# The second layer norm's scale moved from the rows to the exponential, in a decoder layer on one core

## The chip, the cores and the metric

The kernel runs on one core of one Trainium2 chip. The metric is the device time of one execution in microseconds (us), the median of several runs. DVE is VectorE, ACT is ScalarE, POOL is GpSimd, PE is TensorE's matmul, PEld its weight load, SP is SyncE.

## The reference, cut to what matters

64 sequences (batch entries) of 128 tokens with 128 features. Three sublayers follow each other, each with a layer norm ahead and a residual sum behind it. The edited part is the second:

```python
x = x + _L0_attn_ref(_layernorm(x), ...)          # recurrence over the tokens
x = x + _L0_xattn_ref(_layernorm(x), ctx, mask, map_W, map_b)
x = x + _L0_ffn_ref(_layernorm(x), w_router, w_block)

def _L0_xattn_ref(passage, question, q_mask, map_W, map_b):
    scores = einsum('bph,bqh->bpq', passage, question)
    mask = q_mask[:, None, :]
    a = softmax(scores * mask, axis=-1) * mask
    alpha = a / (sum(a, axis=-1, keepdims=True) + 1e-13)
    out = einsum('bpq,bqh->bph', alpha, question)
    return relu(einsum('bph,oh->bpo', out, map_W) + map_b)
```

There are 120 context rows (`question`) for each sequence. The layer norm is `(x - mean) / sqrt(var + 1e-5)` for each token, without learned factors. The third sublayer picks 96 of the 128 tokens by a router score and puts a GELU in their place.

## The kernel before, in words

The 64 sequences are worked on in 16 groups of four (`J = 4`). Tokens lie on the partitions, so a group of x is 128x512 floats; `xs` holds all 16 groups. Most buffers have two slots (`U = 2`), and a group uses slot `group % 2`.

It is a software pipeline written out by hand. Each engine has its own program: `start()` for the warm-up, `step(s)` for one period, `finish()` for the closing stages. `step` is called for stages 2 to 5 as straight code and for stages 6 to 13 in a loop with two stages in its body. In stage `kk` the argument `lag` says which group is meant: `kk - lag`. The order of the calls in each engine's `step` is the order of execution on it; only semaphores tie the engines together. `wait_ge` waits for a count, `reusable` waits until the user of a slot two groups ago is done. In the loop the counts are computed from the loop's index.

What matters around the change, for one stage:

- DVE: attention scaled (`invert`, `scale_attended`), statistics of the coming group (`stats1`), sum into x of attention (L824, `sum_x2`) and of the recurrence (L816, `sum_x1`), maximum of the scores of the group before (L833), eight statistics (L773), eight aggregates (L795), then four Newton steps for 1/sqrt(var) of all three layer norms at once (L732, L736, L738 writes `rstd`, L740 writes `shift` and signals `norm_ready`), and the scan of the recurrence (L748).
- ACT: copies of turned tiles from PSUM (L543), the first layer norm (L575, with `scale=rstd` and `bias=shift`), exponentials of the scores (L553), gate copy (L560), logarithm and exponential for the first guess of 1/sqrt(var) (L531, L533), the third layer norm (L575).
- POOL: map bias added to the attention (L446), `kept` (L454), a small column copy (L437), the context times its mask (L426), then the second layer norm in two instructions: mean subtracted (`centre2`, L404), and times `rstd` (`norm2`, L414).
- PE: attention product (L1130), output product of the recurrence (L1069, L1072), `xn2` and `xn3` turned by four transposes each (L1044), scores (L1096), mapped context (L1084), `xn1` turned, feed-forward product (L1112), probabilities and context turned, input product (L1058, then L1059 for its bias).

The second layer norm has no copy on ACT: POOL makes `xn2`, PE turns it, ACT copies it to `xn2T`, and PE multiplies that with the masked and turned context to scores in PSUM (`s_view`). DVE takes each token's negated maximum over the 120 context rows, and ACT computes the exponential of scores plus that column, one instruction for each of the four sequences.

Of the kernel before, what the change touches and what calls it, by code (L numbers as in the profile page):

```python
# [28 lines left out]
ALU = mybir.AluOpType  # L29
ACT = mybir.ActivationFunctionType  # L30
AX_X = mybir.AxisListType.X

P = 128
J = 4
U = 2
# [6 lines left out]
def decoder_layer(nc: bass.Bass, x, ctx, mask, w_in, b_in, a, b, w_out, b_out, map_W, map_b, w_router, w_block, out):  # L42
    B, S, D = x.shape
# [16 lines left out]
    with ExitStack() as stack:  # L60
        def sb(name, shape, dt=F32):
            return stack.enter_context(nc.sbuf_tensor(name, shape, dt))
# [4 lines left out]
        def sem(name):  # L67
            return stack.enter_context(nc.semaphore(name))
# [34 lines left out]
        xn2 = sb("xn2", [P, U, J, D])  # L103
        xn2T = sb("xn2T", [P, U, J, S])
        probs = sb("probs", [P, U, J, Q])
# [11 lines left out]
        rstd = sb("rstd", [P, U, 3 * J])  # L117
        shift = sb("shift", [P, U, 3 * J])
        negmax = sb("negmax", [P, U, J])
        inv = sb("inv", [P, U, J])  # L120


# [16 lines left out]
        s_view = s_ps[:, 0:J * Q].rearrange("p (j q) -> p j q", j=J)  # L139
# [38 lines left out]
        norm_ready = sem("norm_ready")  # L178
# [10 lines left out]
        maskedT_ready = sem("maskedT_ready")  # L189
        mapped_done = sem("mapped_done")  # L190
        mapped_ready = sem("mapped_ready")
        xn2_centred = sem("xn2_centred")
        xn2_ready = sem("xn2_ready")
        xn2_turned = sem("xn2_turned")
        xn2T_ready = sem("xn2T_ready")
# [1 line left out]
        max_ready = sem("max_ready")  # L197
# [60 lines left out]
        f1, f2, f3, f4 = (Step(kk, 0) for kk in range(FIRST, FIRST + 4))  # L258
        s1, s2, s3, s4, s5 = (Step(kk, 0) for kk in range(LOOP1, LAST + 1))


        LN1, LN2, LN3 = 0, J, 2 * J
# [6 lines left out]
        def sets(s, lag, each=1):  # L269

            return s.upto(lag, each) - FIRST * each

        def reusable(eng, s, lag, signal):

            if s.looped or s.kk - lag >= U:
                eng.wait_ge(signal, s.upto(lag + U))
# [99 lines left out]
        def _(pool):  # L376
# [20 lines left out]
            def centre2(s, lag):  # L397

                if not s.has(lag):
                    return  # L400
                g, p = s.group(lag), s.slot(lag)
                pool.wait_ge(stats_2, s.upto(lag))
                reusable(pool, s, lag, xn2_turned)
                nc.gpsimd.tensor_tensor(xn2[:, p], xs[:, g], mv[:, p, LN2:LN2 + J, 0].unsqueeze(2).broadcast_to([P, J, D]),  # L404
                                        ALU.subtract).then_inc(xn2_centred, 1)

            def norm2(s, lag):

                if not s.has(lag):
                    return  # L410
                p = s.slot(lag)
                pool.wait_ge(norm_ready, sets(s, lag))
                pool.wait_ge(xn2_centred, s.upto(lag))
                nc.gpsimd.tensor_tensor(xn2[:, p], xn2[:, p], rstd[:, p, LN2:LN2 + J].unsqueeze(2).broadcast_to([P, J, D]),  # L414
                                        ALU.mult).then_inc(xn2_ready, 1)

            def mask_context(s, lag):
                if not s.has(lag):
                    return
                g, p = s.group(lag), s.slot(lag)  # L420
                mask_cols = maskT[:].rearrange("q (g j) -> q g j", j=J)[:, g]
                if not s.looped and s.kk == lag:
                    pool.wait_ge(mask_copied, 1)
                pool.wait_ge(c_loaded[p], s.landed(lag))
                reusable(pool, s, lag, masked_turned)
                nc.gpsimd.tensor_tensor(c_masked[:, p], c_in[:, p], mask_cols.unsqueeze(2).broadcast_to([Q, J, D]),  # L426
                                        ALU.mult).then_inc(masked_ready, 1)

            def sum_column(s, lag):

                if not s.has(lag):
                    return
                if not s.looped and s.kk == lag:
                    pool.wait_ge(mask_copied, 2)
                tiny_cols = mask_tiny[:].rearrange("q (g j) -> q g j", j=J)[:, s.group(lag)]
                reusable(pool, s, lag, att_done)
                nc.gpsimd.tensor_copy(c_mapped[:, s.slot(lag), :, D], tiny_cols).then_inc(den_ready, 1)  # L437
# [19 lines left out]
            def sum_up(pair):  # L457
                pool.wait_ge(gelu_ready, pair + 1)
                add_stream(nc.gpsimd, pair).then_inc(summed, 1)

            def start():
                mask_context(f2, -1)
                sum_column(f3, 0)
                mask_context(f3, -1)
                centre2(f3, 0)
                norm2(f3, 0)
                sum_column(f4, 0)
                mask_context(f4, -1)
                centre2(f4, 0)
                norm2(f4, 0)  # L470

            def step(s):
                add_map_b(s, 2)
                keep(s, 3)
                sum_column(s, 0)
                mask_context(s, -1)
                centre2(s, 0)
                norm2(s, 0)

            def finish():  # L480
                add_map_b(s1, 2)
                keep(s1, 3)
                mask_context(s1, -1)
                sum_column(s1, 0)
                centre2(s1, 0)
                norm2(s1, 0)
                add_map_b(s2, 2)
                keep(s2, 3)
                sum_column(s2, 0)
                centre2(s2, 0)  # L490
                norm2(s2, 0)
                add_map_b(s3, 2)
                keep(s3, 3)
                add_map_b(s4, 2)
                keep(s4, 3)
                keep(s5, 3)
                sum_up(0)
                sum_up(2)
                sum_up(4)
                sum_up(6)  # L500
# [3 lines left out]
        def _(act):  # L504
# [41 lines left out]
            def exponentials(s, lag):  # L546
                if not s.has(lag):
                    return
                p = s.slot(lag)
                act.wait_ge(max_ready, s.upto(lag))  # L550
                reusable(act, s, lag, probs_turned)
                for j in range(J):
                    last = nc.scalar.activation(probs[:, p, j], s_view[:, j], ACT.Exp, bias=negmax[:, p, j:j + 1])  # L553
                last.then_inc(probs_ready, 1)

            def copy_gate(s, lag):
# [121 lines left out]
        def _(dve):  # L678
# [122 lines left out]

            def aggregate2(s, lag):
                if s.has(lag):
                    reusable(dve, s, lag, xn2_centred)
                    aggregate(s, lag, LN2, bn2_done, stats_2)

            def aggregate3(s, lag):
# [19 lines left out]
            def maximum(s, lag):  # L827

                if not s.has(lag):
                    return  # L830
                dve.wait_ge(scores_done, s.upto(lag))
                reusable(dve, s, lag, probs_ready)
                nc.vector.tensor_reduce(negmax[:, s.slot(lag)], s_view, AX_X, ALU.max, negate=True).then_inc(max_ready, 1)  # L833

            def gather(part):
                lo, hi = PARTS[part]
# [403 lines left out]
```

## Time and profile before

| | us |
|---|---|
| median of 3 runs | 226.7 |
| lowest and highest run | 225.03 and 227.16 |
| span of the profiled execution | 224.2 |

The span reaches from the first to the last instruction on the core. The profiled execution's own time is not listed apart from its span; what lies around the span is taken as the 2.5 us up to the median. An instruction's row in the trace gives its start and its duration in us from the span's start; `x4` stands for four of the kind merged in one row, whose duration is then that of all four together; in brackets stands the idle time of the engine ahead of it and who ended it. The granted clock (PEclk) is given as a share of 2.4 GHz.

### The profile page before, as it was taken

What the parts mean: (1) busy time and instruction counts of PE and PEld (TensorE: products, weight loads), DVE (VectorE), ACT (ScalarE), POOL (GpSimd) and SP (SyncE); (2) the same over time, 40 slices, a digit from 0 to 9 for tenths busy, and PEclk for the clock granted to TensorE, in tenths of its full rate; (3) what the DMA queues carried; (4) which work ended last, traced back from release to release, by engine and by line L of the source; (5) the groups of instructions that cost most, each with busy time, mean ns of one, the idle gap of its engine ahead of it and who ended that gap; (6) DMA issues with size and microseconds to landing.
All of it is one profiled execution on the core that took longest, in us unless ns stands there. A gap on an engine that the chain in (4) does not pass through costs nothing. (4 is left out here: it accounts for less than half of the span.)

```text
span 224.2 us, 4093 instructions
## 1 busy us (share of the span) xinstructions
PE 157.3 (70%) x1032; PEld 123.3 (55%) x1032; DVE 177.2 (79%) x621; ACT 144.9 (65%) x357; POOL 113.8 (51%) x115
## 2 busy tenths in 40 slices
PE   0468887898988898898988988898885935320000
PEld 0327656677675767677675857676674824220000
DVE  2885869889898989889898989787876376299992
ACT  2543556888869678888879687789656462991000
POOL 5501335757483755757484746657473404498000
PEclk9999999999999999999999999999996695555555
DMA  4842122130303031120303030000000000005576
GB/s 109 196 108 63 52 42 67 25 94 1 91 1 94 4 88 40 55 77 13 91 0 91 0 91 21 22 0 0 0 0 3 0 3 0 0 0 182 156 224 187
DMA packets 25951, 12.84 MB, mean 57 GB/s; under 512 B 1225, under 2 KB 25938, under 8 KB 25938
## 3 DMA queue, kind: packets, MB, share of 16 engines
q1 hardware_dynamic: 25650, 12.62, 20.8%
q10 hardware_dynamic: 288, 0.07, 0.2%
q8 instruction: 5, 0.08, 0.1%
q14 instruction: 8, 0.07, 0.1%
HBM read 8.49 MB, written 4.19 MB: 57 GB/s over the span
## 5 line engine op out<-in xcount | busy, mean ns | idle before, releaser
L575 ACT ACTIVATE xn<-xs,shift,rstd 128x128 f32<-128x128 f32 (+1 forms) x128 | 52.5, 486 | 2.4 <-DVE shift L740 2.3
L773 DVE BATCH_NORM_STATS2 bn<-xs 128x6 f32<-128x128 f32 (+1 forms) x192 | 40.1, 275 | 3.5 <-DMA xs<-in_x 3.3
L404 POOL TENSOR_TENSOR xn<-xs,mv 128x512 f32<-128x512 f32 x16 | 16.7, 1043 | 48.1 <-DVE mv L795 48.1
L1044 PE MATMUL tr<-ident,xn 128*128 128x128 f32 x192 | 30.1, 294 | 5.9 <-ACT xn L575 3.7
L446 POOL TENSOR_TENSOR att<-att,mapb_all 128x512 f32<-128x512 f32 x16 | 20.3, 1270 | 21.3 <-DVE att L766 21.3
L824 DVE SCALAR_TENSOR_TENSOR xs<-att,xs 128x512 f32<-128x512 f32 (+1 forms) x16 | 24.9, 1556 | 6.5 <-POOL att L446 6.5
L1044 PEld LDWEIGHTS tr<-ident,xn 128*128 128x128 f32 x192 | 22.9, 149 | 10.0 <-ACT xn L575 6.7
L553 ACT ACTIVATE probs<-s_ps,negmax 128x120 f32<-128x120 f32 x64 | 17.9, 362 | 15.5 <-DVE negmax L833 15.5
L414 POOL TENSOR_TENSOR xn<-xn,rstd 128x512 f32<-128x512 f32 x16 | 16.7, 1041 | 13.0 <-DVE shift L740 13.0
L1072 PE MATMUL o_ps<-w_outT,yT 128*128 128x128 f32 x128 | 19.1, 295 | 5.6 <-DVE yT L748 5.6
L454 POOL TENSOR_TENSOR kept<-xs,xn 128x512 f32<-128x512 f32 (+1 forms) x16 | 20.4, 1272 | 5.0 <-ACT xn L575 5.0
L1072 PEld LDWEIGHTS o_ps<-w_outT,yT 128*128 128x128 f32 x128 | 16.6, 200 | 10.9 <-DVE yT L748 10.8
L1130 PEld LDWEIGHTS wide<-c_mapped,probsT 120*128 120x128 f32 x128 | 16.4, 199 | 10.7 <-issue 6.3
L1112 PE MATMUL wide<-block_in,xn3T 128*128 128x129 f32 x128 | 19.9, 305 | 2.4 <-ACT xn3T L543 2.4
L543 ACT ACTIVATE xn2T<-tr 128x512 f32<-128x512 f32 x16 | 9.6, 597 | 18.4 <-PE tr L1044 18.3
L1130 PE MATMUL wide<-c_mapped,probsT 120*128 120x129 f32 x128 | 19.1, 294 | 2.4 <-ACT gate L560 2.4
L732 DVE SCALAR_TENSOR_TENSOR refining<-guessed 128x12 f32<-128x12 f32 (+2 forms) x20 | 7.9, 393 | 16.4 <-ACT guessed L533 16.4
L1096 PE MATMUL s_ps<-c_maskedT,xn2T 128*128 128x120 f32 x128 | 18.1, 285 | 3.4 <-ACT xn2T L543 3.4
L1112 PEld LDWEIGHTS wide<-block_in,xn3T 128*128 128x128 f32 x128 | 18.1, 218 | 3.2 <-ACT xn3T L543 3.2
L748 DVE TENSOR_TENSOR_SCAN yT<-decay_row,h_ps 128x512 f32<-128x512 f32 x16 | 19.4, 1213 | 0.1
L1096 PEld LDWEIGHTS s_ps<-c_maskedT,xn2T 128*128 128x128 f32 x128 | 15.5, 191 | 6.5 <-ACT xn2T L543 6.5
L426 POOL TENSOR_TENSOR c_masked<-c_in,maskT 120x512 f32<-120x512 f32 x16 | 17.8, 1115 | 1.9 <-DVE maskT L710 1.0
(93 smaller groups left out, 308.6 us busy)
## 6 DMA issues: line engine op xcount, KB each, us to landing
xs<-in_x SPq DMA_DIRECT2D x16, 256.0 KB, 3.4
out<-gate SPq DMA_DIRECT2D x8, 512.0 KB, 3.3
c_in<-in_ctx SPq DMA_DIRECT2D x16, 240.0 KB, 3.3
w_nat<-in_L_attn_w_in ACTq DMA_DIRECT2D x1, 64.0 KB, 2.8
w_nat<-in_L_attn_w_out SPq DMA_DIRECT2D x1, 64.0 KB, 3.6
w_nat<-in_L_xattn_map_W SPq DMA_DIRECT2D x1, 64.0 KB, 3.4
mapb_all<-in_L_xattn_map_b SPq DMA_DIRECT2D x1, 64.0 KB, 3.6
block_in<-in_L_ffn_w_block SPq DMA_DIRECT2D x1, 64.0 KB, 2.9
```

The source lines that it names most:

```text
L446: nc.gpsimd.tensor_tensor(att[:, p], att[:, p], mapb_all[:].unsqueeze(1).broadcast_to([P, J, D]), ALU.add).then_inc(att_ready, 1)
L454: nc.gpsimd.tensor_tensor(kept[:, s.group(lag)], xs[:, s.group(lag)], xn3[:, s.slot(lag)], ALU.add).then_inc(kept_ready, 1)
L553: last = nc.scalar.activation(probs[:, p, j], s_view[:, j], ACT.Exp, bias=negmax[:, p, j:j + 1])
L575: last = nc.scalar.activation(dst[:, p, j], xs[:, g, j], ACT.Identity, bias=shift[:, p, c:c + 1], scale=rstd[:, p, c:c + 1])
L748: nc.vector.tensor_tensor_scan(yT[:, s.slot(lag)].rearrange("p j t -> p (j t)"), decay_row[:].rearrange("p j t -> p (j t)"), h_ps[:].rearr ...
L773: last = nc.vector.bn_stats(bn[:, s.slot(lag), first + j], xs[:, s.group(lag), j])
L824: nc.vector.scalar_tensor_tensor(flat, att[:, s.slot(lag)].rearrange("p j d -> p (j d)"), 0.0, flat, ALU.max, ALU.add).then_inc(x2_ready, 1)
L1044: last = nc.tensor.transpose(dst[0:cols_, j * rows:(j + 1) * rows], src[0:rows, s.slot(lag), j], ident[0:rows, 0:rows])
L1072: last = nc.tensor.matmul(o_ps[:, j], yT[:, s.slot(lag), j], w_outT[:], start=False, stop=(j == J - 1))
L1096: last = nc.tensor.matmul(s_view[:, j], xn2T[:, s.slot(lag), j], c_maskedT[:, s.slot(lag), j], start=True, stop=True)
L1112: last = nc.tensor.matmul(wide_view[:, j // 2, j % 2], xn3T[:, s.slot(lag), j], block_in[:], start=True, stop=True)
L1130: last = nc.tensor.matmul(wide_view[:, j // 2, j % 2], probsT[:, s.slot(lag), j], c_mapped[:, s.slot(lag), j], start=True, stop=True)
```

## The change

POOL's second instruction of the layer norm is left out, so that `xn2`, `xn2T` and the scores are those of the centred rows without their scale. As the scale is one positive number for each token, which is a partition of the scores, the exponential takes it as its `scale` column. Its bias must then be the negated maximum times the scale: DVE computes it in a new instruction of 128x4 elements behind the reduction. The new column `negpeak` holds the unscaled negated maximum. The semaphore `xn2_centred` is dropped, and `xn2_ready` takes its place; `norm2` is no longer called in POOL's `start`, `step` and `finish`. DVE's new instruction waits for the reduction (`peak_ready`) and for `rstd` (`norm_ready`).

```diff
             def centre2(s, lag):
                 nc.gpsimd.tensor_tensor(xn2[:, p], xs[:, g], mv[:, p, LN2:LN2 + J, 0].unsqueeze(2).broadcast_to([P, J, D]),
-                                        ALU.subtract).then_inc(xn2_centred, 1)
-
-            def norm2(s, lag):
-
-                if not s.has(lag):
-                    return
-                p = s.slot(lag)
-                pool.wait_ge(norm_ready, sets(s, lag))
-                pool.wait_ge(xn2_centred, s.upto(lag))
-                nc.gpsimd.tensor_tensor(xn2[:, p], xn2[:, p], rstd[:, p, LN2:LN2 + J].unsqueeze(2).broadcast_to([P, J, D]),
-                                        ALU.mult).then_inc(xn2_ready, 1)
+                                        ALU.subtract).then_inc(xn2_ready, 1)
...
                 for j in range(J):
-                    last = nc.scalar.activation(probs[:, p, j], s_view[:, j], ACT.Exp, bias=negmax[:, p, j:j + 1])
+                    last = nc.scalar.activation(probs[:, p, j], s_view[:, j], ACT.Exp, bias=negmax[:, p, j:j + 1],
+                                                scale=rstd[:, p, LN2 + j:LN2 + j + 1])
                 last.then_inc(probs_ready, 1)
...
             def aggregate2(s, lag):
                 if s.has(lag):
-                    reusable(dve, s, lag, xn2_centred)
+                    reusable(dve, s, lag, xn2_ready)
                     aggregate(s, lag, LN2, bn2_done, stats_2)
...
                 reusable(dve, s, lag, probs_ready)
-                nc.vector.tensor_reduce(negmax[:, s.slot(lag)], s_view, AX_X, ALU.max, negate=True).then_inc(max_ready, 1)
+                p = s.slot(lag)
+                nc.vector.tensor_reduce(negpeak[:, p], s_view, AX_X, ALU.max, negate=True).then_inc(peak_ready, 1)
+                dve.wait_ge(peak_ready, s.upto(lag))
+                dve.wait_ge(norm_ready, sets(s, lag))
+                nc.vector.tensor_tensor(negmax[:, p], negpeak[:, p], rstd[:, p, LN2:LN2 + J], ALU.mult).then_inc(max_ready, 1)
```

## Rows read from the trace of the kernel before

**Rows 1.** The page, part 1: busy us, share of the span, instructions.

```profile
PE 157.3 (70%) x1032; PEld 123.3 (55%) x1032; DVE 177.2 (79%) x621; ACT 144.9 (65%) x357; POOL 113.8 (51%) x115
```

**Rows 2.** Who waited for whom: us in total, times, longest us.

```profile
ACT probs L553 <- DVE negmax L833: 15.5, 16, 2.8
...
PE tr L1044 <- POOL xn L414: 2.1, 3, 1.1
```

**Rows 3.** Timeline of one looped stage: start, us, engine, line, operation, tiles.

```profile
107.21 0.64 DVE L833 TENSOR_REDUCE negmax<-s_ps 128x4 f32<-128x480 f32 x1
...
107.78 1.63 DVE L773 BATCH_NORM_STATS2 bn<-xs 128x6 f32 x8
107.89 1.12 ACT L553 ACTIVATE probs<-s_ps,negmax 128x120 f32<-128x120 f32 x4 [0.83 <-DVE negmax L833]
...
110.03 0.30 ACT L531 ACTIVATE log_var<-mv,eps_col 128x12 f32<-128x12 f32 x1
110.13 1.04 POOL L404 TENSOR_TENSOR xn<-xs,mv 128x512 f32<-128x512 f32 x1 [2.40 <-DVE mv L795]
...
110.61 0.59 DVE L732 SCALAR_TENSOR_TENSOR refining<-guessed 128x12 f32<-128x12 f32 x1 [0.66 <-ACT guessed L533]
110.94 0.38 PE L1059 MATMUL h_ps<-ones_bf,bias_parts 65*128 65x512 bf16 x1
...
111.65 0.17 DVE L740 SCALAR_TENSOR_TENSOR shift<-mv,rstd 128x12 f32<-128x12 f32 x1
111.74 1.21 DVE L748 TENSOR_TENSOR_SCAN yT<-decay_row,h_ps 128x512 f32<-128x512 f32 x1
111.90 1.04 POOL L414 TENSOR_TENSOR xn<-xn,rstd 128x512 f32<-128x512 f32 x1 [0.72 <-DVE shift L740]
111.95 1.65 ACT L575 ACTIVATE xn<-xs,shift,rstd 128x128 f32 x4
...
113.89 0.91 PEld L1044 LDWEIGHTS tr<-ident,xn 128*128 128x128 f32 x8
```

**Rows 4.** Groups by line and shape: count, busy us, mean ns, idle before.

```profile
L531 ACT ACTIVATE log_var<-mv,eps_col 128x12 f32<-128x12 f32 x12 | 3.7, 304 | 1.4 <-DVE mv L795 0.5
...
L533 ACT ACTIVATE guessed<-log_var 128x12 f32<-128x12 f32 x12 | 2.5, 212 | 0.4
...
L738 DVE SCALAR_TENSOR_TENSOR rstd<-refining,guessed 128x4 f32<-128x4 f32 x4 | 0.6, 162 | 0.1
```

**Rows 5.** Timeline of one stage ahead of the loop.

```profile
59.88 0.48 DVE L732 SCALAR_TENSOR_TENSOR refining<-guessed 128x12 f32<-128x12 f32 x1 [0.67 <-ACT guessed L533]
60.21 0.38 PE L1059 MATMUL h_ps<-ones_bf,bias_parts 65*128 65x512 bf16 x1
...
60.89 1.21 DVE L748 TENSOR_TENSOR_SCAN yT<-decay_row,h_ps 128x512 f32<-128x512 f32 x1
```

**Rows 6.** Timeline of the warm-up stages.

```profile
15.65 1.21 DVE L748 TENSOR_TENSOR_SCAN yT<-decay_row,h_ps 128x512 f32<-128x512 f32 x1
...
23.43 1.22 DVE L748 TENSOR_TENSOR_SCAN yT<-decay_row,h_ps 128x512 f32<-128x512 f32 x1
...
24.45 0.66 PE L1044 MATMUL tr<-ident,xn 128*128 128x128 f32 x4 [1.06 <-POOL xn L414]
...
25.17 1.05 PE L1072 MATMUL o_ps<-w_outT,yT 128*128 128x128 f32 x8
...
30.88 0.17 DVE L732 SCALAR_TENSOR_TENSOR refining<-guessed 128x8 f32<-128x8 f32 x1 [1.88 <-ACT guessed L533]
```

**Rows 7.** Timeline of closing stages; then one stretch (busy us by engine, PEclk).

```profile
161.75 0.29 DVE L732 SCALAR_TENSOR_TENSOR refining<-guessed 128x8 f32<-128x8 f32 x1 [0.86 <-ACT guessed L533]
...
172.06 0.17 DVE L732 SCALAR_TENSOR_TENSOR refining<-guessed 128x8 f32<-128x8 f32 x1 [1.02 <-ACT guessed L533]
...
178.29 0.66 DVE L833 TENSOR_REDUCE negmax<-s_ps 128x4 f32<-128x480 f32 x1 [1.81 <-PE s_ps L1096]
...
172.00:175.00 3.00, 2.22 (x11) 1.95 (x10) 0.67 (x4) 2.16 (x6) 1.12 (x2) 0.50 0.00 0
```

More of the change, by code:

```diff
@@ L119, in decoder_layer @@
         negmax = sb("negmax", [P, U, J])
+        negpeak = sb("negpeak", [P, U, J])
         inv = sb("inv", [P, U, J])
@@ L191, in decoder_layer @@
         mapped_ready = sem("mapped_ready")
-        xn2_centred = sem("xn2_centred")
+        peak_ready = sem("peak_ready")
         xn2_ready = sem("xn2_ready")
@@ L465, in start @@
                 centre2(f3, 0)
-                norm2(f3, 0)
                 sum_column(f4, 0)
@@ L469, in start @@
                 centre2(f4, 0)
-                norm2(f4, 0)
             def step(s):
@@ L477, in step @@
                 centre2(s, 0)
-                norm2(s, 0)
             def finish():
@@ L485, in finish @@
                 centre2(s1, 0)
-                norm2(s1, 0)
                 add_map_b(s2, 2)
@@ L490, in finish @@
                 centre2(s2, 0)
-                norm2(s2, 0)
                 add_map_b(s3, 2)
```

## The prediction

> **What bounds the kernel now.** I read the page's busy shares first, then the table of who waited for whom, then one period of the loop instruction by instruction, and last the stretches before and behind the loop. The shares only say that DVE is the fullest engine (79% of the span) and that POOL is half idle [rows 1]. The table of waits says what the edited instructions are worth: POOL's scaling of `xn2` (L414) held PE up 3 times in 16, for 2.1 us in all, while ACT waited 15.5 us, in all 16 groups, for the maximum that the change lengthens [rows 2]. So the removed work is rarely waited for and the added work always is.
>
> The loop's period shows why [rows 3]. It closes over DVE, ACT and POOL together. DVE finishes the maximum (L833) at 107.85. ACT starts the four exponentials at 107.89 and then works without a gap through the `xn1T` and gate copies to the logarithm (L531) at 110.03; its guess releases DVE's L732 at 110.61. DVE meanwhile has done its eight statistics and eight aggregates, and these release POOL's centring (L404) at 110.13. L732 should take 0.17 us like its neighbours and takes 0.59: it ends at 111.20, 0.03 behind the end of L404 (111.17). L732 reads two SBUF operands, and it is held while POOL runs. So ACT's guess has some 0.42 us of slack here, and what sets the end of L732 is DVE's aggregates plus POOL's centring. From L732 on DVE is a chain without slack (L736, L738, L740, scan, attention, sums, maximum) until the next L833. L414 runs from 111.90 to 112.94, beside the scan, and PE turns `xn2` only after the output product, at 113.89: it is off this cycle by about 0.9 us.
>
> **The change part by part.**
>
> *L414 removed, 16 x 1.04 us of POOL.* In the loop it gives back nothing: its consumer on PE stands behind the output product, which waits for the scan. What gave PE a wait: 1.06 us in the last warm-up stage [rows 6] and two waits of PE in the first two closing stages. In the warm-up stage PE turns `xn2` at 24.45, then the output product runs at 25.17, though its scan was over at 24.65 [rows 6]. With `xn2` ready earlier the product starts at about 24.69, 0.48 earlier; the sum into x, the scores and the maximum behind it come about 0.47 earlier. In the closing stages PE's earlier turn lets scores come earlier, but L833 stands on DVE behind the sums, which wait for POOL's two steps on the attention; the gain I take there is zero (bounds 0 and the remaining 1.0 us of the table).
>
> *A second DVE instruction behind the maximum, 16 times.* It has 128x4 elements and waits for the reduction before it. The nearest form on DVE (L738 on 128x4) takes 0.16 us [rows 4]. A waited-for successor leaves a gap: between the end of L732 and the start of L740 lie 0.45 us for two instructions of 0.17, so 0.03 to 0.04 for each of three gaps [rows 3]. The instruction behind it may again start early, as the statistics do now: they begin 0.07 before L833 ends, and the scan 0.08 before L740 ends [rows 3]. So 0.03 + 0.16 = 0.19 us on DVE, and 0.19 on ACT's start. It has two SBUF operands, so POOL could hold it. L404 follows 2.40 us of idle, so POOL has been free since 107.73, 0.12 before L833 ends, and it is not held (0.1 us if it were). Its other wait, on the scale, is for a value of the step before. Queued behind it on DVE are the statistics, hence the aggregates, POOL's centring and ACT's guess: nothing hides the 0.19. Bounds: 0.08 if the waited gap vanished and the overlap stayed, 0.30 if held by POOL too.
> The Trainium skill ("VectorE: DVE Perf Modes", section "The DRAIN you can't avoid") says that a semaphore between chained DVE instructions costs nothing extra, because the pipe drains anyway. By it the new instruction would cost only its own 0.08 us of start-to-start, and the sum would be about 1.8 us lower; the rows differ, since unwaited neighbours overlap by 0.07 and waited ones leave 0.03.
>
> *A per-token scale on 64 exponentials.* No exponential here has both a bias and a scale column. Lower bound: L531 differs from L533 in a bias column, 304 against 212 ns on the same 12 elements, 0.09 us for a column [rows 4]; four in a row 0.37. Upper bound: the normalisation (L575) has both columns and four take 1.65 us against 1.12 for the four exponentials [rows 3], 0.53, but it also has 8 columns more in each and reads SBUF. I take 0.37, the row that differs in the column alone.
>
> *How much of the 0.37 is hidden.* In a looped step two covers count. The guess first: ACT comes 0.19 + 0.37 later, POOL's centring 0.19 later; 0.42 covers 0.37. PE: the probabilities are turned, then the context, then the input product, whose last matmul (L1059) ends at 111.32, and the scan starts at 111.74 [rows 3]; less 0.03 of hand-over that leaves 0.38 of cover, again just enough. So a looped step costs 0.19 to 0.21; 8 of them 1.6 us. If the scale costs 0.53, 0.15 more each. In the four unlooped steps ahead the covers are thinner: L1059 ends at 60.59 and the scan starts at 60.89, 0.26 of cover, so 0.11 is exposed; the guess has 0.31 (L732 takes 0.48) [rows 5]. 4 x (0.19 + 0.11) = 1.2 us. In the last warm-up stage DVE waits 1.88 us for ACT's guess [rows 6], so everything counts: -0.47 + 0.19 + 0.37 = +0.1.
>
> *The closing stages.* In the first, L732 is held for only 0.12 (0.29 against 0.17) [rows 7]: 0.19 + 0.37 - 0.12 = 0.44. In the second L732 takes its plain 0.17 and has waited 1.02 for ACT; PE has waited for the exponentials, and through gate, attention, turns and scores it delays the last L833, which waits 1.81 for PE [rows 7]: 0.56 in full. In the third the chain runs from L833 over exponentials, guess, layer norm and GELU to the end: 0.56. Sum 1.6 us. Behind it the tail only shifts.
>
> **Sum:** 0.1 + 1.2 + 1.6 + 1.6 = 4.5 us on a span of 224.2, 228.7. The profiled span lies 2.5 us under the median of the runs (226.7) and 0.8 under the fastest; I add the difference to the median: 231.2. A measurement of this kernel tells about 1% (2.3 us) from no change.
>
> **The rivals.**
> 1. *Mostly absorbed (within 1%).* The new DVE instruction costs its lower bound, 0.08, and the scale hides in all but the three closing stages: 13 x 0.08 + 3 x 0.45 - 0.5 = 1.9 us, 228.6. For it: ACT and PE do idle before each exponential group. Against: the idle time lies before, not behind, the exponentials, and the waited gaps are plain in the rows. 15%.
> 2. *Not slower, even faster: POOL's removed instruction frees DVE.* The mechanism is the one that holds L732: a DVE instruction with two SBUF operands stands while POOL runs. If L414 slowed the scan beside it by even a third of its 1.04 us, 16 x 0.35 = 5.6 us would come back, with 0.5 from the start against 5.0 of added cost: 225.6; from 0.5 us a group on it would be faster by over 1%. Against: the scan takes 1.21 us beside L414 [rows 3], and 1.21 at 15.65 too, five us before POOL's first centring [rows 6]; it reads one of its operands from PSUM. 6%, most of it within 1%.
> The Trainium skill ("GPSIMD Engine Reference", section "Key points") says that GpSimd shares its SBUF interfaces with VectorE and contends with instructions that have two SBUF inputs. L732 agrees; by that rule less POOL work should help, but it helps only where L414 meets such an instruction, and I find none.
> 3. *Slower still.* The scale costs 0.53 (16 x 0.15 = 2.4 us more) or the longer idle stretches before the turned probabilities let TensorE's clock fall. At 172 to 175 us the granted clock was 0.50 (1.2 GHz), after PE had waited for exponentials [rows 7]; PE is busy for some 7 of the 10 us of a stage [rows 1], and matmuls there could take up to twice as long; I take 2 us for one such stage, an estimate. PE's idle time before the turned probabilities grows by 0.56 us in each step. Either gives about 234. 9%.
>
> **How the numbers follow.** Forecast 70%, rivals 15, 6 and 9. Predicted time 231.2. The range leaves out 2 in 10: 228.7 (the lower bounds of both new costs, with closing stages) to 233.8 (scale at 0.53). Faster by over 1%: the deep end of rival 2, 4%. Within 1%: rival 1, the rest of rival 2 and a little noise, 16%. Slower: 80%.
>
> **What the changed profile would show.** The new DVE instruction at 0.16 us, 0.03 behind L833; exponentials at about 0.45 us each, four in 1.45 to 1.55; L732's held part shrunk from 0.42 to near 0.02 in the loop; a loop period of 10.4 against 10.2; PE's warm-up wait of 1.06 gone; the closing stages 1.6 us longer. I am wrong if the scale column costs nothing on ACT, if the period does not grow, if something beside L414 (scan or aggregates) becomes shorter, or if TensorE's clock changes inside the loop.

## The result and the profile after

| | us |
|---|---|
| the kernel before, median of 4 runs | 226.31 (225.03 to 227.16) |
| the changed kernel, median of 4 runs | 231.56 (231.29 to 232.12) |
| ratio, 95% interval | 1.0247 [1.0197, 1.0296] |
| span of the profiled execution, before and after | 224.2 and 229.5 |

The change costs 5.2 us in the medians and 5.3 us in the two spans; 4.5 were forecast. The profile after puts the cost where the prediction's sum had it, except in the warm-up; how far the closing stages can be trusted is said at the end.

The page, part 1, of the changed kernel: POOL lost its 16.9 us, ACT gained 4.0 and DVE 1.0, and the kernel became slower [rows 1].

```profile
PE 156.3 (68%) x1032; PEld 124.5 (54%) x1032; DVE 178.2 (78%) x637; ACT 148.9 (65%) x357; POOL 96.9 (42%) x99
```

Who waited for whom, changed kernel. The three waits of PE for POOL's L414 are gone, and PE now waits 18.1 us for the exponentials, where it waited 9.3; ACT's wait for the maximum grew from 15.5 to 20.4 [rows 2].

```profile
ACT probs L539 <- DVE negmax L824: 20.4, 16, 3.3
...
PE tr L1035 <- ACT probs L539: 18.1, 16, 2.7
```

The same looped stage as in [rows 3], changed kernel. L821 is the reduction, L824 the product, L405 the centring, L719 the first Newton step, L735 the scan, L1050 the end of PE's input product.

```profile
109.86 0.64 DVE L821 TENSOR_REDUCE negpeak<-s_ps 128x4 f32<-128x480 f32 x1
...
110.54 0.16 DVE L824 TENSOR_TENSOR negmax<-negpeak,rstd 128x4 f32<-128x4 f32 x1
...
110.62 1.64 DVE L760 BATCH_NORM_STATS2 bn<-xs 128x6 f32 x8
110.74 1.48 ACT L539 ACTIVATE probs<-s_ps,negmax,rstd 128x120 f32<-128x120 f32 x4 [1.03 <-DVE negmax L824]
...
112.99 1.04 POOL L405 TENSOR_TENSOR xn<-xs,mv 128x512 f32<-128x512 f32 x1 [2.61 <-DVE mv L782]
...
113.66 0.40 DVE L719 SCALAR_TENSOR_TENSOR refining<-guessed 128x12 f32<-128x12 f32 x1 [0.86 <-ACT guessed L519]
...
114.15 0.38 PE L1050 MATMUL h_ps<-ones_bf,bias_parts 65*128 65x512 bf16 x1
...
114.59 1.21 DVE L735 TENSOR_TENSOR_SCAN yT<-decay_row,h_ps 128x512 f32<-128x512 f32 x1
```

Read it in four steps. The product starts 0.04 us behind the reduction, takes 0.16, and the statistics start 0.08 before its end: 0.76 from reduction to statistics, against 0.57 before, so 0.19. The four exponentials take 1.48 instead of 1.12. The first Newton step is held until 114.06 (L405 ends at 114.03), but starts so late that the held part has shrunk from 0.42 to 0.23 us. And PE's input product ends at 114.53, only 0.06 before the scan: in [rows 3] that distance was 0.42. The cover on PE is spent; of POOL's hold 0.23 us is left. The stage has grown by little more than the product: reduction to reduction is 10.39 us (109.86 to 120.25) against 10.19.

Where the reduction starts in each stage shows the whole account (starts in us, from the two traces):

| stage | before | after | later by | so this part costs | forecast |
|---|---|---|---|---|---|
| last of the warm-up | 27.15 | 27.44 | 0.29 | 0.29 | -0.47 |
| first ahead of the loop | 36.31 | 37.15 | 0.84 | 0.55 | 0.56 |
| first of the loop | 76.64 | 78.68 | 2.04 | 1.20 in four stages | 1.2 |
| first closing stage | 158.16 | 161.81 | 3.65 | 1.61 in eight stages | 1.6 |
| second closing stage | 168.22 | 172.32 | 4.10 | 0.45 | 0.44 |
| third closing stage | 178.29 | 182.94 | 4.65 | 0.55 | 0.56 |
| end of the span | 224.2 | 229.5 | 5.3 | 0.65 | 0.56 |

Groups by line and shape, changed kernel: the exponential with both columns has 449 ns, and the product has the 0.16 us of its neighbour in [rows 4].

```profile
L539 ACT ACTIVATE probs<-s_ps,negmax,rstd 128x120 f32<-128x120 f32 x64 | 23.6, 449 | 20.4 <-DVE negmax L824 20.4
...
L824 DVE TENSOR_TENSOR negmax<-negpeak,rstd 128x4 f32<-128x4 f32 x16 | 2.6, 163 | 0.5
```

### The profile page after: what moved, and what is told of

Same layout as the page of the kernel before. It is cut to its first block and busy times, and to the rows that moved or that the text cites. A ratio compares the mean times of both kernels' runs of the same rounds, so it can differ in the third digit from the quotient of the medians.

```text
span 229.5 us, 4085 instructions
## 1 busy us (share of the span) xinstructions
PE 156.3 (68%) x1032; PEld 124.5 (54%) x1032; DVE 178.2 (78%) x637; ACT 148.9 (65%) x357; POOL 96.9 (42%) x99
## 5 line engine op out<-in xcount | busy, mean ns | idle before, releaser
L405 POOL TENSOR_TENSOR xn<-xs,mv 128x512 f32<-128x512 f32 x16 | 16.7, 1042 | 53.7 <-DVE mv L782 53.7
L539 ACT ACTIVATE probs<-s_ps,negmax,rstd 128x120 f32<-128x120 f32 x64 | 23.6, 449 | 20.4 <-DVE negmax L824 20.4
L1035 PEld LDWEIGHTS tr<-ident,xn 128*128 128x128 f32 x192 | 23.5, 151 | 8.4 <-ACT xn L562 8.0
L1035 PE MATMUL tr<-ident,probs 128*120 128x128 f32 x64 | 10.4, 286 | 18.1 <-ACT probs L539 18.1
L1121 PEld LDWEIGHTS wide<-c_mapped,probsT 120*128 120x128 f32 x128 | 17.1, 199 | 8.6 <-issue 5.6
L719 DVE SCALAR_TENSOR_TENSOR refining<-guessed 128x12 f32<-128x12 f32 (+2 forms) x20 | 6.0, 299 | 20.0 <-ACT guessed L519 20.0
L1087 PE MATMUL s_ps<-c_maskedT,xn2T 128*128 128x120 f32 x128 | 18.9, 292 | 3.4 <-ACT xn2T L529 3.4
L1103 PE MATMUL wide<-block_in,xn3T 128*128 128x129 f32 x128 | 19.3, 300 | 2.4 <-ACT xn3T L529 2.4
L1087 PEld LDWEIGHTS s_ps<-c_maskedT,xn2T 128*128 128x128 f32 x128 | 16.2, 199 | 6.5 <-ACT xn2T L529 6.5
L1121 PE MATMUL wide<-c_mapped,probsT 120*128 120x129 f32 x128 | 18.0, 285 | 2.4 <-ACT gate L547 2.4
L735 DVE TENSOR_TENSOR_SCAN yT<-decay_row,h_ps 128x512 f32<-128x512 f32 x16 | 19.4, 1215 | 0.2
L1103 PEld LDWEIGHTS wide<-block_in,xn3T 128*128 128x128 f32 x128 | 17.4, 211 | 3.2 <-ACT xn3T L529 3.2
L417 POOL TENSOR_TENSOR c_masked<-c_in,maskT 120x512 f32<-120x512 f32 x16 | 17.7, 1105 | 2.0 <-DVE maskT L697 1.0
```

The lines of the kernel that those rows point to most:

```text
L735: nc.vector.tensor_tensor_scan(yT[:, s.slot(lag)].rearrange("p j t -> p (j t)"), decay_row[:].rearrange("p j t -> p (j t)"), h_ps[:].rearr ...
L1035: last = nc.tensor.transpose(dst[0:cols_, j * rows:(j + 1) * rows], src[0:rows, s.slot(lag), j], ident[0:rows, 0:rows])
L1087: last = nc.tensor.matmul(s_view[:, j], xn2T[:, s.slot(lag), j], c_maskedT[:, s.slot(lag), j], start=True, stop=True)
L1103: last = nc.tensor.matmul(wide_view[:, j // 2, j % 2], xn3T[:, s.slot(lag), j], block_in[:], start=True, stop=True)
L1121: last = nc.tensor.matmul(wide_view[:, j // 2, j % 2], probsT[:, s.slot(lag), j], c_mapped[:, s.slot(lag), j], start=True, stop=True)
```

## The experiments

Twelve runs follow, one of them the changed kernel once more. The ratio is always to the kernel before, run on the same chip beside them. "Period" is reduction to reduction, or scan to scan, in the loop.

### Each half alone, and neither

The product alone (here and below, lines of a diff are cut to the part that changes):

```diff
-ACT.Exp, bias=negmax[:, p, j:j + 1], scale=rstd[:, p, LN2 + j:LN2 + j + 1])
+ACT.Exp, bias=negpeak[:, p, j:j + 1])
```

> The changed kernel without the scale column on the exponentials: DVE still multiplies the negated maximum by the scale and ACT still waits for that product, but the exponential has only its bias column and that is the unscaled maximum. The second layer norm's scale is thereby left out of the result. My theory (each cost counts behind its own cover): the product costs 0.19 us in each of 16 stages, nothing hides it, and the warm-up gives back 0.47: +2.6 us on the kernel before. Rival (the product hides in DVE's wait for ACT's guess, and all of the loss is ACT's column): within 0.5 us of the kernel before. Second rival (the growth is one shared wait, so either half alone shows the whole): +4.5 or more.

Median 229.35 us, ratio 1.0133 [1.0083, 1.0184]: +3.0. Period 10.27 ahead of the loop (10.08 before) and 10.39 in it. The product costs its 0.19 in full, also without the column. The rival of a hidden product is out, and so is that of one shared wait.

The scale column alone (`maximum` signals `max_ready` itself, the product is out):

```diff
-nc.vector.tensor_tensor(negmax[:, p], negpeak[:, p], rstd[:, p, LN2:LN2 + J], ALU.mult).then_inc(max_ready, 1)
...
-ACT.Exp, bias=negmax[:, p, j:j + 1],
+ACT.Exp, bias=negpeak[:, p, j:j + 1],
```

> The changed kernel without DVE's product: the exponential keeps both columns, scale and bias, and the bias is the unscaled negated maximum, so the probabilities are off by a factor for each token (the maximum is not scaled). My theory: 0.36 us more for ACT's four exponentials (now measured: 1.48 against 1.12), of which 0.38 to 0.42 is covered in the looped stages (0 left), 0.26 in the four stages ahead of the loop (0.10 left each), 0.12 in the first closing stage and nothing in the last two and in the last warm-up stage: +1.8, less 0.47 of the warm-up, +1.3 us on the kernel before. Rival (no cover, the column counts 16 times): +5.3 us.

Median 228.37 us, ratio 1.0093 [1.0058, 1.0129]: +2.1, forecast +1.3; some 0.5 us of the difference is the warm-up, whose reduction at 27.20 is 0.05 later than before and not 0.47 earlier. Period 10.19 ahead of the loop (+0.11) and 10.19 in it (+0.00). The column is covered in the loop in full, and ahead of it as far as PE's cover of 0.26 reaches. A factor for each token cancels in the division by the sum, so this kernel computes the same softmax with one instruction less than the change; what it gives up is only that the shift is no longer the exact maximum.

In its loop the first Newton step shows part of POOL's hold being used, 0.39 us in place of the 0.51 to 0.59 of the kernel before, with the period unchanged:

```profile
100.79 1.04 POOL L405 TENSOR_TENSOR xn<-xs,mv 128x512 f32<-128x512 f32 x1 [2.40 <-DVE mv L782]
...
101.47 0.39 DVE L719 SCALAR_TENSOR_TENSOR refining<-guessed 128x12 f32<-128x12 f32 x1 [0.87 <-ACT guessed L519]
```

Neither, so that only L414 is gone:

```diff
-nc.vector.tensor_tensor(negmax[:, p], negpeak[:, p], rstd[:, p, LN2:LN2 + J], ALU.mult).then_inc(max_ready, 1)
...
-ACT.Exp, bias=negmax[:, p, j:j + 1], scale=rstd[:, p, LN2 + j:LN2 + j + 1])
+ACT.Exp, bias=negpeak[:, p, j:j + 1])
```

> Only the removal: POOL's L414 is gone, DVE has no product and the exponential has no scale column. The second layer norm's scale is left out of the result altogether. My theory: L414 was off the loop's cycle, so only the warm-up gains, 0.3 to 0.5 us: -0.4 us on the kernel before. Rival (POOL's 16 x 1.04 us stood in DVE's way): -3 us or more.

Median 225.88 us, ratio 0.9945 [0.9907, 0.9983]: -0.4 in the medians. Period 10.08 and 10.19, as before to 0.01 us. The 16.8 us of POOL were worth nothing in the loop. The interval of the ratio stands for -2.1 to -0.4 us, but no such gain is in the profile: from the first reduction to the last it takes 151.12 us against 151.14 before. From the first to the third scan this kernel takes 15.95 us against 15.92 before (16.06 to 32.01, 15.65 to 31.57), so in sum the 0.47 us forecast for the warm-up isn't there either. In its parts, 0.37 comes between the second and the third scan (7.77 against 8.14), and 0.40 is lost between the first and the second (8.18 against 7.78).

### What holds the first Newton step

The kernel before, POOL's centring behind the Newton steps:

```diff
 def centre2(s, lag):
-    pool.wait_ge(stats_2, s.upto(lag))
+    pool.wait_ge(norm_ready, sets(s, lag))
```

> The kernel before, with POOL's centring waiting for the Newton steps (norm_ready) instead of the aggregates, so that POOL is idle while DVE runs the first Newton step; nothing is left out. My theory (L732 is held by POOL's centring because both use two SBUF operands): L732 falls from 0.59 to 0.17 us in the loop, the stage becomes some 0.2 to 0.38 us shorter (PE's input product or POOL's later end of xn2 is what is late next), -2.5 to -4 us. Rival (L732 is slow for another reason, its wait for ACT): L732 keeps 0.5 us, time unchanged, or slower since xn2 is ready 0.5 us later in the closing stages.

Median 227.68 us, ratio 1.0071 [1.0037, 1.0105]: slower by 1.4 us, while -2.5 to -4 was expected. The mechanism of the hold was right. All twelve first Newton steps on 128x12 elements fall to 171 ns, from a mean of 528:

```profile
L732 DVE SCALAR_TENSOR_TENSOR refining<-guessed 128x12 f32<-128x12 f32 x12 | 2.1, 171 | 8.3 <-ACT guessed L533 8.3
```

So this instruction of DVE, which reads two SBUF operands, doesn't run beside POOL's, which does too: it stands until POOL's is over. The Trainium skill ("GPSIMD Engine Reference", section "Key points") names this contention; the trace agrees and gives its size here.

A larger hold of the same form stands in the loop of all these kernels, and no run touches it. The sum of the attention into x (L824 of the kernel before, two SBUF operands) takes 1.64 us where POOL's `kept` started first, and 0.69 at 34.96 us, where it starts ahead of POOL's mask. There the mask is what stands, 1.54 us instead of 1.04:

```profile
104.87 1.27 POOL L454 TENSOR_TENSOR kept<-xs,xn 128x512 f32 x1
105.05 1.64 DVE L824 SCALAR_TENSOR_TENSOR xs<-att,xs 128x512 f32 x1 [0.19 <-POOL att L446]
```

```profile
34.96 0.69 DVE L824 SCALAR_TENSOR_TENSOR xs<-att,xs 128x512 f32<-128x512 f32 x1 [0.19 <-POOL att L446]
35.02 1.54 POOL L426 TENSOR_TENSOR c_masked<-c_in,maskT 120x512 f32<-120x512 f32 x1
```

What it would be worth to move `kept` away from it is not shown.

In the run with the late centring the gain was eaten by what is late next. The timeline of its loop shows POOL without a gap from the centring to the attention's bias, which starts 0.39 us after the attention is there (114.88 + 0.69 = 115.57):

```profile
113.78 1.04 POOL L404 TENSOR_TENSOR xn<-xs,mv 128x512 f32<-128x512 f32 x1 [3.85 <-DVE shift L740]
...
114.88 0.69 DVE L766 TENSOR_TENSOR att<-wide,inv 128x512 f32<-128x512 f32 x1
114.96 1.04 POOL L414 TENSOR_TENSOR xn<-xn,rstd 128x512 f32<-128x512 f32 x1
...
115.96 1.27 POOL L446 TENSOR_TENSOR att<-att,mapb_all 128x512 f32<-128x512 f32 x1
```

Two stages take 20.34 us from scan to scan (103.38 to 123.72), a mean period of 10.17 against 10.19 before, and the warm-up loses 2.2 us (its third scan starts at 33.75 instead of 31.57), since the second layer norm there is on the path.

The same edit in the changed kernel, where POOL has only one instruction:

> The changed kernel with POOL's centring behind the Newton steps (norm_ready instead of stats_2); nothing is left out. My theory (the cover is used up: the input product ends 0.06 us before the scan starts, so PE is late next): the first Newton step falls from 0.40 to 0.17 us in the loop, but the period stays within 0.05 us of 10.39, time within 1 us of the changed kernel (231.3). Rival (DVE is the only bound): 0.23 us a stage, -3 us on the changed kernel.

Median 231.52 us, ratio 1.0242 [1.0209, 1.0275]. The first Newton step takes 0.17, the period is 10.38: PE's input product is late next, as forecast. In the loop of this kernel the hold costs nothing any more.

### The warm-up's missing gain

> The changed kernel once more, unaltered, for a second profile and more times. Theory (the 0.65 us by which the warm-up stages are late at the second scan come from the moment at which TensorE's matmuls become fast, which differs between executions): the second scan lies anywhere between 23.2 and 24.3 us, the stages behind it have the same lengths as in the first profile (10.38 ahead of the loop, 10.39 in it). Rival (the change itself delays the warm-up): the second scan at 24.0 to 24.2 again. Time 231.5 us, 5.2 above the kernel before.

Median 231.07 us, ratio 1.0215 [1.0177, 1.0253]. Periods 10.38 and 10.39 again. The second scan is at 23.74: inside the theory's range, and earlier than the rival's 24.0 to 24.2. Yet both say part of it. PE is what made the first profile late: the same four transposes take 1.06 us there and 0.60 here (0.60 to 1.06 in all the profiles), and the first Newton step behind them starts late and is hardly held. First profile:

```profile
20.51 1.06 PE L1035 MATMUL tr<-ident,xn 128*128 128x128 f32 x4
...
23.15 0.18 DVE L719 SCALAR_TENSOR_TENSOR refining<-guessed 128x8 f32<-128x8 f32 x1 [2.09 <-ACT guessed L519]
```

The granted clock is 1.00 from 10 us on in both, so why the transposes differ is not shown. But with PE in time the change still delays the second scan, by 0.41 us, and the timeline of this second profile shows why:

```profile
20.10 0.60 PE L1035 MATMUL tr<-ident,xn 128*128 128x128 f32 x4
...
21.02 1.04 POOL L405 TENSOR_TENSOR xn<-xs,mv 128x512 f32<-128x512 f32 x1 [10.31 <-DVE mv L782]
22.01 0.19 POOL L428 COPY c_mapped<-mask_tiny 120x4 f32<-120x4 f32 x1
22.16 1.04 POOL L417 TENSOR_TENSOR c_masked<-c_in,maskT 120x512 f32<-120x512 f32 x1
22.28 0.93 DVE L719 SCALAR_TENSOR_TENSOR refining<-guessed 128x8 f32<-128x8 f32 x1 [1.34 <-ACT guessed L519]
...
23.74 1.21 DVE L735 TENSOR_TENSOR_SCAN yT<-decay_row,h_ps 128x512 f32<-128x512 f32 x1
```

L414 used to wait for the Newton steps, and what is queued behind it on POOL waited with it. With L414 gone, the context mask (L417, two SBUF operands) of the next group starts at 22.16, runs to 23.20, and holds DVE's first Newton step to 23.21. From the first to the second scan it takes 8.19 us here, and 8.18 or 8.19 in the kernels with the product alone, with the column alone, with neither, and without the maximum (below, scale on the exponential). It takes 7.78 in the kernel before, and 7.60 to 7.69 where the centring waits for the Newton steps and PE is in time. In the four profiles where the transposes take 1.00 us or more it is 8.34 to 8.41, with L414 (one of them) or without. So the mask's early start costs 0.4 to 0.6 us where PE is in time, and where PE is that late it costs next to nothing: the two don't add, the later one counts. Either takes back what PE gains behind the second scan.

To put the old order back in the warm-up alone:

```diff
 def start():
     ...
     centre2(f3, 0)
+    pool.wait_ge(norm_ready, sets(f3, 0))
     sum_column(f4, 0)
     mask_context(f4, -1)
```

> The changed kernel, with one wait put back on POOL in the warm-up alone: the column copy and the context mask of the last warm-up stage stand behind the Newton steps, where the removed L414 used to keep them. Nothing is left out. Theory (in the warm-up the removal lets the mask, which has two SBUF operands, start during the first Newton step and hold it): that step takes 0.17 us again instead of 0.93 (0.18 and a late PE in the first profile), and from the first to the third scan it takes 16.1 us, as against 16.52 in the second profile of the changed kernel. Rival (the warm-up is late only because of TensorE's clock): 16.5 or more.

One execution, 232.18 us. The step takes 0.17 as expected, but the two scans are 8.40 apart and the first and third 16.74. In this execution, as in the first profile of the change (8.41 and 16.74), PE's four transposes in that stage took 1.06 us where the second profile has 0.60, and the input product, not DVE, set the second scan. By its number the rival stands. The run shows that the order of POOL's work makes no difference when PE is late (8.40 with the wait, 8.41 without); on the time it is inconclusive, and what the wait is worth with PE in time stays open.

### The product on POOL

The product goes from DVE to POOL, where `scale_peak` stands ahead of `centre2` in each stage:

```diff
-    nc.vector.tensor_tensor(negmax[:, p], negpeak[:, p], rstd[:, p, LN2:LN2 + J], ALU.mult).then_inc(max_ready, 1)
+def scale_peak(s, lag):
+    pool.wait_ge(peak_ready, s.upto(lag))
+    nc.gpsimd.tensor_tensor(negmax[:, p], negpeak[:, p], rstd[:, p, LN2:LN2 + J], ALU.mult).then_inc(max_ready, 1)
```

> The changed kernel with the product of the negated maximum and the scale computed by POOL, which is idle then, in place of DVE; nothing is left out. DVE is as long as before, the exponentials start about 0.3 us after the maximum. My theory (what counts is the path over ACT and PE once the covers of 0.26 to 0.42 us are used up): each looped stage costs 0.25 to 0.3, the four ahead of it 0.4, the closing ones 0.55 to 0.7: +5.5 to +6.5 us on the kernel before, no better than the change. Rival (DVE's own time is all that counts): +1.5 to +2.5 us, as without the product.

Median 232.27 us, ratio 1.0254 [1.0202, 1.0305]: +5.8, period 10.46. DVE has nothing added, and the kernel is as slow as the change. POOL answers 0.08 us after the reduction, takes 0.20, and ACT starts 0.04 later: the exponentials begin 0.32 behind the reduction instead of 0.04. Past the covers it is the path over ACT and PE that counts, not DVE's own time.

```profile
110.55 0.64 DVE L833 TENSOR_REDUCE negpeak<-s_ps 128x4 f32<-128x480 f32 x1
...
111.27 0.20 POOL L413 TENSOR_TENSOR negmax<-negpeak,rstd 128x4 f32<-128x4 f32 x1 [0.20 <-DVE negpeak L833]
111.51 1.48 ACT L551 ACTIVATE probs<-s_ps,negmax,rstd 128x120 f32<-128x120 f32 x4 [1.11 <-POOL negmax L413]
```

### Without the maximum

The scores here stay under 64 in size, so that the exponential doesn't overflow without a shift; the four kernels of this part leave the guard out, with every call of `maximum`. The first two differ in where the scale is. The edit to the kernel before:

```diff
-act.wait_ge(max_ready, s.upto(lag))
+act.wait_ge(scores_done, s.upto(lag))
-ACT.Exp, bias=negmax[:, p, j:j + 1])
+ACT.Exp)
```

And to the changed kernel, with the same wait:

```diff
-act.wait_ge(max_ready, s.upto(lag))
+act.wait_ge(scores_done, s.upto(lag))
-ACT.Exp, bias=negmax[:, p, j:j + 1], scale=rstd[:, p, LN2 + j:LN2 + j + 1])
+ACT.Exp, scale=rstd[:, p, LN2 + j:LN2 + j + 1])
```

> The kernel before with the maximum left out (it left the softmax unchanged but for overflow: here the scores stay under 64 in size): the exponential has no bias column and starts as soon as the scores are there; the scale stays on POOL. My theory (the loop closes over DVE, which has no slack): each stage loses DVE's 0.57 us of start-to-start, a looped stage takes 9.62 instead of 10.19, the closing stages lose 0.6 to 1.0 each, together -9 to -10 us on the kernel before. Rival (PE's feed-forward and input product are late next and hold the stage): L732 stays held, period 9.9 or more, -3 to -5 us.

> The changed kernel with the maximum and its product left out: the exponential has only the scale column and waits for the scores alone. My theory (a column is a column, and L414 was off the cycle): equal to the kernel before without the maximum within 1 us, the four exponentials take 1.12 us instead of some 0.75, and that is covered in the loop, exposed in the closing stages; -9 us on the kernel before. Rival (the freed POOL time counts once DVE is shorter): 1 us or more faster than the other. Second rival (ACT becomes the bound with the column): 2 us or more slower than the other.

Scale on POOL: median 216.16 us, with one execution of 517.8 us that is left out of the ratio, and 215.43 without it; ratio 0.9547 [0.9498, 0.9596]. Scale on the exponential: 215.41 us, ratio 0.9525 [0.949, 0.9561]. Both periods are 9.62, as expected, and the two kernels are equal (spans 213.5 and 213.4). The gain, 11 us, is larger than the 9 to 10 expected. What the reduction took from DVE in the loop came back one for one. The groups show the price of a column by itself, once without any and once with the scale alone:

```profile
L553 ACT ACTIVATE probs<-s_ps 128x120 f32<-128x120 f32 x64 | 11.7, 266 | 1.7 <-PE s_ps L1083 1.7
```

```profile
L539 ACT ACTIVATE probs<-s_ps,rstd 128x120 f32<-128x120 f32 x64 | 17.5, 355 | 2.6 <-PE s_ps L1069 2.6
```

266, 355 and 449 ns for none, one and both: about 0.09 us for each column.

Then the centring behind the Newton steps in both, with the edit shown above:

> The changed kernel without maximum and product (the exponential has the scale column alone and no shift; scores stay under 64), and with POOL's centring behind the Newton steps. Theory: here the input product ends 0.57 us before the scan, so the 0.42 us for which the first Newton step is held can come back, and POOL's one instruction ends before the attention needs POOL: period 9.25 to 9.4 instead of 9.62, -3 to -5 us on the same kernel without the late centring (215.4). Rival (ACT or PE, both over 9 us busy in a stage, are late next): less than 1 us.

> The kernel before (scale on POOL, two instructions) without the maximum and with POOL's centring and scaling both behind the Newton steps. Theory (two instructions of 1.04 us there push POOL's step on the attention, as they did when the maximum was still in): the period stays at 9.5 to 9.6, the warm-up loses 2 us, so +0 to +2 us on the kernel before without the maximum (216.2), and 4 us or more slower than the form with the scale on the exponential. Rival (the place of the scale makes no difference): equal to that form within 1 us.

Scale on the exponential: median 211.66 us, ratio 0.9366 [0.9332, 0.9399], period 9.24. Scale on POOL: 220.08 us, ratio 0.9706 [0.9665, 0.9747], period 9.61. With one instruction POOL can stand back from the Newton steps and still be free for the attention; with two it can't, as in the run above with the maximum still in. So here the change's idea pays. Between these two kernels it is 8.4 us, but the late centring hurts the form with two instructions: it is 4.6 us slower than its own form without it (215.43), where 0 to 2 was expected, 2.4 of that in the warm-up (third scan at 33.60 instead of 31.22) and most of the rest behind the last scan. Against that best form with the scale on POOL the single instruction is worth 3.8 us. The timeline of the faster kernel: the first Newton step is short, the centring starts after the last (L726), and ends 0.78 us before POOL is needed.

```profile
103.75 0.17 DVE L718 SCALAR_TENSOR_TENSOR refining<-guessed 128x12 f32<-128x12 f32 x1 [0.67 <-ACT guessed L519]
103.91 0.38 PE L1032 MATMUL h_ps<-ones_bf,bias_parts 65*128 65x512 bf16 x1
...
104.45 1.21 DVE L734 TENSOR_TENSOR_SCAN yT<-decay_row,h_ps 128x512 f32<-128x512 f32 x1
...
104.72 1.04 POOL L405 TENSOR_TENSOR xn<-xs,mv 128x512 f32<-128x512 f32 x1 [3.29 <-DVE shift L726]
...
106.54 1.27 POOL L437 TENSOR_TENSOR att<-att,mapb_all 128x512 f32<-128x512 f32 x1 [0.78 <-DVE att L752]
```

It beats both kernels of this study, for inputs whose scores can't overflow. A form that keeps a shift and is faster than the kernel before was not found: the column alone is at 1.0093, the kernel before with the late centring at 1.0071.

## Why the prediction was right or wrong

The time (231.56 against 231.2) and the direction were right. Of the terms of the sum one missed, the warm-up; one reading of the loop, ACT's slack, was off without harm; and two things besides the mechanism help the number. The change was forecast as 4.5 us and measured as 5.2, while the base came down from 226.7 (three runs) to 226.3 (four). And the closing stages hang on the clock.

1. *L414 gives nothing in the loop:* right. With neither new cost the periods are unchanged.
2. *The product, 0.19 us with nothing to hide it:* right, 0.19 in the rows and 0.19 to 0.20 a stage in the run with the product alone. The Trainium skill's sentence on semaphores ("VectorE: DVE Perf Modes", section "The DRAIN you can't avoid") would have put it at 0.08; the trace after agrees with the rows instead: a waited-for neighbour leaves 0.04, an unwaited one overlaps by 0.08.
3. *The scale column, 0.37 for four:* right, 0.36 (1.48 against 1.12). The upper bound, 0.53 from the normalisation, was too high, as the prediction suspected.
4. *The covers:* PE's was right to 0.02 us. The column alone costs 0.00 in the loop and 0.11 a stage ahead of it, as the covers of 0.38 and 0.26 say, and in the changed kernel it is used up: with POOL's hold taken away there, the period stays. That the other cover was a hold of DVE by POOL was shown by moving the centring in the kernel before. Its size was wrong: 0.23 us of the hold is left, not 0.02. The prediction had ACT work "without a gap" from the exponentials to the logarithm. But the logarithm reads DVE's aggregates (`mv`), and before the change it started 0.67 us behind the gate copy; after it, 0.48. Before:

```profile
109.33 0.62 DVE L795 BATCH_NORM_AGGREGATE mv<-bn 128x2 f32<-128x6 f32 x8
109.36 0.63 ACT L560 ACTIVATE gate<-wide 128x516 f32 x1
```

After:

```profile
112.57 0.62 ACT L547 ACTIVATE gate<-wide 128x516 f32 x1
...
113.05 0.33 ACT L517 ACTIVATE log_var<-mv,eps_col 128x12 f32<-128x12 f32 x1
```

So ACT had 0.19 us more to give, 0.42 + 0.19 = 0.61 in all, and 0.61 less the column's 0.36 leaves 0.25, near the 0.23 seen. It did no harm, as PE's cover ends first.
5. *The warm-up, -0.47 and then +0.56:* the second half was right (0.55), the first wrong: the reduction is 0.29 later instead of 0.47 earlier. Behind the second scan most of the gain came: from that scan to the reduction it takes 3.36 us against 3.72. The output product starts 0.05 us behind the scan's end instead of 0.52, but takes 1.16 instead of 1.05. What went wrong lies ahead of the second scan, 8.41 us from the first against 7.78. The prediction followed L414's consumer on PE and not what is queued behind L414 on POOL. That starts earlier too, and the hold it describes for the loop then happens in the warm-up, where it had not happened before: 0.41 us in the second profile. In the first profile, the one of the table, PE's transposes came late on top and set the scan alone, 0.63 us later than before.
6. *The closing stages, 1.56 in sum:* 1.65 measured, and in part by luck. The 0.55 of the second compares two executions whose granted clock fell to 0.50 for a like stretch (from 171 to 177 us before, from 176 to 182 after). In the second profile of the changed kernel it didn't fall there, and from the second to the third reduction it takes 8.33 us, against 10.07 before.

Rival 1 falls with steps 2 and 6. Rival 2 (POOL's work held DVE) described a mechanism that is real and was just not met by L414. Rival 3's fallen clock didn't come inside the loop. In the closing stages the clock does move, and not in every execution: from the second to the third reduction it takes 10.62 us in one profile of the changed kernel and 8.33 in the other. These are the windows of the two, first the longer one (granted clock in the column behind the engines: 0.50 is 1.2 GHz, 1.00 is 2.4 GHz):

```profile
176.00:182.00 6.00, 5.22 (x23) 4.71 (x23) 1.54 (x6) 3.85 (x10) 1.89 (x3) 0.50 0.01 3
```

```profile
176.00:182.00 6.00, 4.10 (x32) 3.65 (x32) 3.19 (x9) 3.88 (x10) 2.54 (x3) 1.00 0.01 4
```

PE had waited 2.73 us for the exponentials ahead of both, so that wait alone doesn't decide it; what does is not shown.

```profile
174.73 0.65 PE L1035 MATMUL tr<-ident,probs 128*120 128x128 f32 x4 [2.73 <-ACT probs L539]
```

```profile
174.40 0.65 PE L1035 MATMUL tr<-ident,probs 128*120 128x128 f32 x4 [2.73 <-ACT probs L539]
```

The clock is the larger part of the 2.4 us between their spans (229.5 and 227.1), and so of the spread within one kernel; half a per cent between two kernels can't be read from single spans here, while a stage's length in the loop repeats to 0.01 us.

## What to carry to other kernels

Before moving an operation, find the cycle that a stage closes over, and how much each other path into it could be later: a cost is hidden up to exactly that cover, and a removal outside the cycle returns nothing, however busy it looked. Ask of a removed instruction not only who waited for it but what is queued behind it: that starts earlier, and may collide with something that ran alone. When a change costs more than it gives, look for the bound that it unlocks: here the single POOL instruction was worth 3.8 us once the maximum was gone and the centring could step aside. And where one instruction is seen held, look for others of the same form: the longer hold, beside `kept`, stayed in every kernel here.

## What the runs showed of the hardware

- A DVE instruction with two SBUF operands stood until POOL's two-operand instruction was over: the first Newton step 0.93 us in place of 0.17, ending 0.01 us behind POOL; the sum into x 1.64 in place of 0.69; the new product once 0.40 in place of 0.16 (at 181.01 us in the second profile, beside `kept`). Where DVE's started first, POOL's stood: the context mask 1.54 in place of 1.04. The first Newton step on 128x12 elements takes 0.17 in every stage of the loop when POOL is idle. The scan, with one operand in PSUM, was not held (1.21 us beside POOL and alone).
- ScalarE's exponential of 128x120 elements takes 266, 355 and 449 ns with no, one and two columns of scale and bias.
- POOL does a product of 128x4 elements in 0.20 us, DVE in 0.16, but through POOL the exponentials start 0.32 us behind the reduction and through DVE 0.24.
